# Layer norm by token halves: the norm of one half issued between the matrix products of the other, without stage barriers

**Profiler page.** The page is one execution under the profiler, slowest core; times in us unless marked ns, Lnnn a source line. Parts: engine busy times, 40 slices in busy tenths (PEclk is TensorE's granted clock), DMA queues, the critical chain, the costliest instruction groups (busy, mean ns, idle before and its releaser), DMA issues. The chain is left out here.

```text
span 2804.0 us, 42466 instructions
## 1 busy us (share of the span) xinstructions
PE 2589.1 (92%) x15248; PEld 2071.9 (74%) x15248; DVE 1448.5 (52%) x2183; ACT 1084.9 (39%) x2074; POOL 904.8 (32%) x569
## 2 busy tenths in 40 slices
PE   4899989889979989999999989999999989999898
PEld 2677757668756757778888868888888858877576
DVE  5444766442255642224444447887777762211464
ACT  3331435343144524313333345545445433413452
POOL 3120620134530032204444445555455513320000
PEclk8999999999999999999999989999999999999999
DMA  2311277551323201014444332222222201110510
GB/s 71 44 27 46 106 147 96 31 35 41 42 60 82 39 31 38 29 40 135 146 145 143 127 105 83 90 82 82 81 67 73 79 16 41 34 48 29 106 46 31
DMA packets 246539, 195.88 MB, mean 70 GB/s; under 512 B 108236, under 2 KB 190036, under 8 KB 245394
## 3 DMA queue, kind: packets, MB, share of 16 engines
q1 hardware_dynamic: 246418, 194.22, 28.8%
HBM read 129.43 MB, written 44.04 MB: 62 GB/s over the span
## 5 line engine op out<-in xcount | busy, mean ns | idle before, releaser
L517 PE MATMUL banks<-xn_hi,w_hi 128*128 128x512 f32 x1488 | 599.1, 403 | 24.8 <-DVE xn_lo L703 10.5
L517 PE MATMUL banks<-xn_hi,w_lo 128*128 128x512 f32 x1488 | 588.1, 395 | 0.0
L517 PE MATMUL banks<-xn_lo,w_hi 128*128 128x512 f32 x1488 | 587.5, 395 | 0.0
L517 PEld LDWEIGHTS banks<-xn_hi,w_hi 128*128 128x128 f32 x1488 | 284.6, 191 | 88.2 <-POOL xn_lo L703 15.2
L517 PEld LDWEIGHTS banks<-xn_hi,w_lo 128*128 128x128 f32 x1488 | 284.1, 191 | 61.4
L517 PEld LDWEIGHTS banks<-xn_lo,w_hi 128*128 128x128 f32 x1488 | 285.3, 192 | 56.2
L505 DVE TENSOR_TENSOR w_lo<-banks,w_hi 128x512 fp32r<-128x512 f32 (+4 forms) x164 | 100.8, 624 | 368.0 <-ACT w_hi L497 363.7
L851 POOL TENSOR_TENSOR h_lo<-sgf,h_hi 128x512 fp32r<-128x512 f32 (+1 forms) x94 | 121.0, 1288 | 402.0 <-ACT h_hi L814 402.0
L2078 POOL TENSOR_TENSOR qk_raw<-qk_raw,rms 128x1024 f32<-128x1024 f32 x64 | 160.1, 2502 | 268.4 <-DMA qk_raw<-qk_scratch 255.2
L1678 POOL TENSOR_TENSOR ssq<-ssq,sq 128x512 f32<-128x512 f32 x128 | 165.2, 1290 | 186.6 <-ACT sq L1649 186.6
L1666 DVE TENSOR_SCALAR raw<-banks,cols 128x512 f32<-128x512 f32 x128 | 103.7, 810 | 183.5 <-ACT sq L1649 183.5
(11 more groups left out here) (239 smaller groups left out, 5572.2 us busy)
## 6 DMA issues: line engine op xcount, KB each, us to landing
qk_scratch<-raw SPq DMA_DIRECT2D x64, 512.0 KB, 3.0
qk_raw<-qk_scratch SPq DMA_DIRECT2D x64, 512.0 KB, 3.8
nat<-in_L_ffn_w SPq DMA_DIRECT2D x60, 256.0 KB, 2.6
head_scratch<-stage SPq DMA_DIRECT2D x8, 1024.0 KB, 3.9
st_qs<-st_hi SPq DMA_DIRECT2D x64, 128.0 KB, 2.6
nat<-in_L_attn_Wq SPq DMA_DIRECT2D x32, 256.0 KB, 3.2
nat<-in_L_attn_Wk SPq DMA_DIRECT2D x32, 256.0 KB, 3.4
nat<-in_L_attn_Wv SPq DMA_DIRECT2D x32, 256.0 KB, 3.6
```

What stands on the lines that cost most here:

```text
L517: mm = nc.tensor.matmul(to[half][:, :], w[0:n, j, k * P:(k + 1) * P], r, start=first and k == 0 and x == 0, stop=last and k == len(rows) - ...
```

**Starting point.**

| what | before |
|---|---|
| median of 3 runs (lowest to highest) | 2797.55 us (2797.44 to 2806.64) |
| the profiled execution: its time, its span | 2805.8 us, 2804.0 us |
| TensorE busy | 2589.1 us, 92% of the span |
| VectorE, ScalarE, GpSimd busy | 52%, 39%, 32% |
| TensorE's mean granted clock | 0.965 |

**Task.**

```python
def _layernorm(x, axis=-1, eps=1e-05):
    m = jnp.mean(x, axis=axis, keepdims=True)
    v = jnp.var(x, axis=axis, keepdims=True)
    return (x - m) / jnp.sqrt(v + eps)
...
    xn = _layernorm(x, axis=-1)
    x = x + _L0_attn_ref(xn, ...) + _L0_ffn_ref(xn, ...)
    xn = _layernorm(x, axis=-1)
    x = x + _L1_attn_ref(xn, ...) + _L1_ffn_ref(xn, ...)
...
```

**Modification.** The barriers `start`, `wo0`, `wo1` and `att2` go. The sum over features is done in two steps: GpSimd adds the four tiles of a half, and one product with the matrix of 1/512 gives the mean; VectorE adds the four squared tiles, and four products with one column give the variance with the tokens on partitions (128 x 4 numbers). Root and reciprocal work on these, and four products with the identity spread them over the partitions again. `wo` does all of half 0 and then all of half 1, the norm of half 0 is issued beside the products of half 1, and the norm of half 1 beside the first two pairs of gate and up chunks of half 0 (`pe_up_first`). In the first chunk the products with `xn_hi` come ahead of those with `xn_lo`. Each engine's `xn_lo` tiles are parted by even and odd `k`, in place of by halves. At the start ScalarE turns out the first half before it splits the tables of group numbers, and VectorE does two steps of the table of scales that GpSimd did. The adapter work on GpSimd moves by two feature tiles. The core of the diff:

```diff
-        STAGES = ["start", "up0", "down0", "in0", "att0", "wo0",
-                  "up1", "down1", "in1", "prep1", "att1", "wo1",
-                  "up2", "down2", "qk2", "rms2", "att2",
+        STAGES = ["up0", "down0", "in0", "att0",
+                  "up1", "down1", "in1", "prep1", "att1",
+                  "up2", "down2", "qk2", "rms2",
...
-        def pe_start(pe, s):
+        def pe_start(pe, s, norm):
...
+            for half in range(NH):
+                pe_mean(pe, norm, half)
+            for half in range(NH):
+                pe_var(pe, norm, half)
+                pe_spread_inv(pe, norm, half)
+        def dve_start(dve, norm):
...
+            dve_scales(dve, 0)
             dve_hots(dve)
...
+            dve_scales(dve, 1)
             for half in range(NH):
+                dve_centre(dve, norm, half)
+            for half in range(NH):
+                dve_squares(dve, norm, half)
+                dve_inverse(dve, norm, half)
+                dve_scale_x(dve, norm, half)
+                dve_low_x(dve, norm, half)
+        def act_start(act, s, norm):
+            def evacuate(half):
                 for k in range(KT):
                     n = KT * half + k
                     act.wait_ge(step_a.sem, s.a0 + n + 1)
                     nc.scalar.activation(xT[:, k, at(half)], turn_bank[n % 2][:, :], ACT.Copy).then_inc(out_read.sem, 1)
+            act.wait_ge(cst_in.sem, cst_in.count)
+            nc.scalar.activation(ident16[:, :], ident, ACT.Copy)
+            nc.scalar.activation(mask16[:, :], cst[:, C_MASK:C_MASK + P], ACT.Copy)
+            evacuate(0)
+            act_hots(act)
+            evacuate(1)
+            act_zeros(act)
+            act_squares(act, norm, 0)
+            act_root(act, norm, 0)
+            act_squares(act, norm, 1)
+            act_high_x(act, norm, 0)
+            act_root(act, norm, 1)
+            act_high_x(act, norm, 1)
...
+        def pool_sum(pool, s, half, k):
+            pool.wait_ge(out_read.sem, s.src + KT * half + k + 1)
+            first = xT[:, 0, at(half)]
+            if k > 1:
+                pool.wait_ge(ln_sums.sem, s.s0 + (KT - 1) * half + k - 1)
+                first = s.sum[:, half, :]
+            nc.gpsimd.tensor_tensor(s.sum[:, half, :], first, xT[:, k, at(half)], ALU.add).then_inc(ln_sums.sem, 1)
+        def pe_mean(pe, s, half):
+            pe.wait_ge(ln_sums.sem, s.s0 + (KT - 1) * (half + 1))
+            nc.tensor.matmul(acc[1][half][:, :], cst[:, C_MEAN:C_MEAN + P], s.sum[:, half, :], start=True, stop=True)\
+              .then_inc(step_a.sem, 1)
+        def dve_centre(dve, s, half):
+            dve.wait_ge(step_a.sem, ln_turn(s, "mean", half))
+            for k in range(KT):
+                nc.vector.tensor_tensor(s.cen[:, k, at(half)], xT[:, k, at(half)], acc[1][half][:, :], ALU.subtract)\
                   .then_inc(step_b.sem, 1)
...
+        def act_squares(act, s, half):
+            if half:
+                act.wait_ge(step_a.sem, ln_turn(s, "var", 0))
             for k in range(KT):
...
+                act.wait_ge(step_b.sem, s.b0 + KT * half + k + 1)
+                nc.scalar.activation(s.sq[:, k, :], s.cen[:, k, at(half)], ACT.Square).then_inc(step_c.sem, 1)
+        def dve_squares(dve, s, half):
+            for k in range(1, KT):
+                dve.wait_ge(step_c.sem, s.c0 + (KT + 1) * half + k + 1)
+                if k > 1:
+                    dve.wait_ge(step_d.sem, s.d0 + 2 * KT * half + k - 1)
+                nc.vector.tensor_tensor(s.sq[:, 0, :], s.sq[:, 0, :], s.sq[:, k, :], ALU.add).then_inc(step_d.sem, 1)
+        def pe_var(pe, s, half):
+            pe.wait_ge(step_d.sem, s.d0 + 2 * KT * half + KT - 1)
+            for tt in range(TTS):
+                mm = nc.tensor.matmul(acc[1][half][:, tt:tt + 1], s.sq[:, 0, tt * P:(tt + 1) * P], cst[:, C_MEAN:C_MEAN + 1],
+                                      start=True, stop=True)
+            mm.then_inc(step_a.sem, 1)
+        def act_root(act, s, half):
+            act.wait_ge(step_a.sem, ln_turn(s, "var", half))
+            nc.scalar.activation(ln_rows[:, half, :], acc[1][half][:, 0:TTS], ACT.Sqrt, bias=eps[:, 0:1]).then_inc(step_c.sem, 1)
+        def dve_inverse(dve, s, half):
+            dve.wait_ge(step_c.sem, s.c0 + (KT + 1) * (half + 1))
+            nc.vector.reciprocal(ln_rows[:, half, :], ln_rows[:, half, :]).then_inc(step_d.sem, 1)
+        def pe_spread_inv(pe, s, half):
+            pe.wait_ge(step_d.sem, s.d0 + 2 * KT * half + KT)
+            for tt in range(TTS):
+                mm = nc.tensor.matmul(acc[1][half][:, tt * P:(tt + 1) * P], ln_rows[:, half, tt:tt + 1].broadcast_to([P, P]),
+                                      ident, start=True, stop=True)
+            mm.then_inc(step_a.sem, 1)
+        def dve_scale_x(dve, s, half):
+            dve.wait_ge(step_a.sem, ln_turn(s, "spread", half))
+            for k in range(KT):
+                nc.vector.tensor_tensor(s.cen[:, k, at(half)], s.cen[:, k, at(half)], acc[1][half][:, :], ALU.mult)\
+                  .then_inc(step_d.sem, 1)
+        def act_high_x(act, s, half):
+            for k in range(KT):
+                act.wait_ge(step_d.sem, s.d0 + 2 * KT * half + KT + k + 1)
+                nc.scalar.activation(xn_hi[:, k, at(half)], s.cen[:, k, at(half)], ACT.Copy).then_inc(step_e.sem, 1)
+        def low_x(eng, e, s, half, k):
+            eng.wait_ge(step_e.sem, s.e0 + KT * half + k + 1)
+            e.tensor_tensor(xn_lo[:, k, at(half)], s.cen[:, k, at(half)], xn_hi[:, k, at(half)].bitcast(F32), ALU.subtract)\
+             .then_inc(xn_done[k % 2].sem, 1)
+        def dve_low_x(dve, s, half):
+            for k in range(0, KT, 2):
+                low_x(dve, nc.vector, s, half, k)
+        def pool_low_x(pool, s, half):
+            for k in range(1, KT, 2):
+                low_x(pool, nc.gpsimd, s, half, k)
+        def pe_xn(pe, s, half, k):
+            pe.wait_ge(xn_done[k % 2].sem, s.xn0[k % 2] + KT // 2 * half + k // 2 + 1)
+        def pe_close(pe, s, up, work):
+            def ahead(j):
+                pe_up_ahead(pe, up, j, j, j // 2)
+            for part in range(2):
+                work(0, part)
+            pe_mean(pe, s, 0)
+            ahead(0)
+            for part in range(2):
+                work(1, part)
+            ahead(1)
+            for part in range(2):
+                work(2, part)
+            pe_var(pe, s, 0)
+            ahead(2)
+            work(3, 0)
+            pe_spread_inv(pe, s, 0)
+            work(3, 1)
+        def act_close(act, s, up):
+            nc.scalar.activation(ln_spare[:, 0:1], eps[:, 0:1], ACT.Sqrt)
+            act_hi(act, up, 0, 0, ALL)
+            act_squares(act, s, 0)
+            act_hi(act, up, 1, 1, ALL)
+            act_root(act, s, 0)
+            act_hi(act, up, 2, 2, ALL)
+            act_high_x(act, s, 0)
+        def dve_close(dve, s, up, evacuate):
+            evacuate(0)
+            dve_centre(dve, s, 0)
+            evacuate(1)
+            dve_squares(dve, s, 0)
+            dve_lo(dve, up, 0, 0, ALL)
+            dve_lo(dve, up, 1, 1, ALL)
+            evacuate(2)
+            dve_inverse(dve, s, 0)
+            dve_lo(dve, up, 2, 2, ALL)
+            dve_scale_x(dve, s, 0)
+            low_x(dve, nc.vector, s, 0, 0)
+            evacuate(3)
+            low_x(dve, nc.vector, s, 0, 2)
+        def pool_close(pool, s):
+            for k in range(1, KT):
+                pool_sum(pool, s, 0, k)
+            for k in range(1, KT - 1):
+                pool_sum(pool, s, 1, k)
+            pool_low_x(pool, s, 0)
+            pool_sum(pool, s, 1, KT - 1)
...
+        def pe_up_half_first(pe, s, i, half):
+            to = acc[i % 2][half]
+            pe.wait_ge(lo.sem, s.lo0 + i + 1)
+            for x, (w, r) in enumerate(((w_hi, xn_hi), (w_lo, xn_hi), (w_hi, xn_lo))):
+                for k in range(KT):
+                    if x == 0:
+                        pe.wait_ge(step_e.sem, s.norm.e0 + KT * half + k + 1)
+                    if x == 2:
+                        pe_xn(pe, s.norm, half, k)
+                    mm = nc.tensor.matmul(to[:, :], w[:, i, k * P:(k + 1) * P], r[:, k, at(half)], start=k == 0 and x == 0,
+                                          stop=k == KT - 1 and x == 2)
+            mm.then_inc((half0, used)[half].sem, 1)
+        def pe_up_first(pe, s):
+            pe_up_ahead(pe, s, 3, 3, 1)
+            pe_up_half_first(pe, s, 0, 0)
+            pe_mean(pe, s.norm, 1)
+            pe.wait_ge(lo.sem, s.lo0 + 2)
+            pe_up_half(pe, s, 1, 0)
+            pe.wait_ge(lo.sem, s.lo0 + 3)
+            pe.wait_ge(gate_read.sem, s.gate0 + 1)
+            pe_up_half(pe, s, 2, 0)
+            pe_var(pe, s.norm, 1)
+            pe.wait_ge(lo.sem, s.lo0 + 4)
+            pe.wait_ge(up_read.sem, s.up0 + 1)
+            pe_up_half(pe, s, 3, 0, range(KT // 2))
+            pe_spread_inv(pe, s.norm, 1)
+            pe_up_half(pe, s, 3, 0, range(KT // 2, KT))
```

(190 more changed lines are left out.)

281 lines of the change are left out of this document (116 added, 165 removed).

**Effect.** Run time went down by 1.3%.

The changed kernel takes 2763.24 us (median of 4 runs, 2760.79 to 2764.24), against 2798.6 us (median of 4) for the kernel before: the ratio is 0.9866 with a 95% interval of 0.9846 to 0.9886. The forecast was 2735 us with 2715 to 2760, so the direction was right and the gain too large: 62 us were forecast, 35 us came. The kernel before varies more than the changed one: in later runs it had medians of 2804.8 us (13 runs) and 2807.0 us (7 runs), and its profiled execution took 2805.8 us.

A forecast was written before the change was run, and what follows sets the result against it. TensorE was taken to bound the kernel where the change acts, with each norm a serial chain; three norms giving 55 us and the start some 7, together 62, led to 2735 us, range 2715 to 2760.

The forecast's parts named there:

- the overlap: Norms of layers 1 to 3: each half's chain fits beside the other half's products; 18.5 us gained per norm, together 55.
- the start: Start of the launch: ScalarE's tables leave the chain, VectorE drops two reciprocals, adds six sums; dequantization ends some 7 us earlier.
- The price of a norm: Each of three norms costs about 13.5 us in place of 32: 8.4 us of TensorE's work and some 5 of waits.
- the 16 us of sums: Layer 3's norm before the change: 16 float32 products of 0.88 us on TensorE, read as 16 of the norm's 32 us.
- The feared starvation: Second half's chain starves TensorE, 96 products at the lower clock: a norm costs 37 us, time about 2812; slower 0.02.

**Why the prediction was right about the overlap and wrong about the start.**

**The main cause of the gain is the overlap, as forecast.** The forecast was that the chain of one half's norm fits beside the other half's products, so that each of the three norms between layers costs 13.5 us in place of 32 and gives 18.5. From the first product of `wo` in layer 1 to the turn of up's eighth chunk, a stretch with the same products, the kernel before took 80.2 us (528.6 to 608.8) and the changed one 61.7 (534.3 to 596.0): 18.5 us less; the same stretch gave 16.9 us in layer 2 and 17.6 in layer 3. Over the whole stages the three norms give 16.1, 16.6 and 17.2 us, 49.9 us in place of 55. That it is the overlap, and not the smaller sums and reciprocals alone, was shown by leaving the new arithmetic and putting the norms back behind barriers: that kernel took 2808.5 us, 0.28% more than the kernel before. Its TensorE waited 6.4 and 7.9 us for VectorE in layer 1's norm. In its trace the three stages gave 3.8 us in place of 49.9, and its start lost the 5.2 us that the changed kernel loses there too.

**The price of a norm came out near the forecast, in other shares.** In layer 3 TensorE's own instructions for the norm took 6.9 us (8.4 forecast) and its waits 3.3 (some 5 forecast); the twelve products of the first chunk of each half, which follow the splitting of the norm's result, took 3.0 us more than at the full pace of 0.227 us, their waits left out. That is 13.2 us, where 13.5 were forecast. In the price before, the 16 us of sums are right as a reading (8.83 and 7.03 us), but 16 products of 0.88 us are 14.1: the first block ran at a granted clock of 0.80, the second at 1.00.

**Inside the overlap the smaller sums do count.** With the means of layers 1 to 3 as four products each again, beside the other half, the three stages took 9.6 us more than in the changed kernel, of 16 us of added products (the whole kernel 2774.1 us in place of 2763.2). Once the chain is hidden, TensorE's own instructions are what is left, and most of what it is given there shows in these stages. What the overlap gives with the old sums of squares and the wide reciprocals was not tried.

**A small part came back at a barrier.** Layer 1 gave 18.5 us up to its eighth chunk and 16.1 at its end. The change moves the adapter work on GpSimd later by two feature tiles, and the barrier behind up then waits for GpSimd. TensorE's waits after the change, between 700 and 710 us (engine and line, what it waited for, us in total, times, longest):

```profile
PE banks L446 <- POOLq L377: 3.6, 1, 3.6
PE banks L446 <- DVE w_lo L510: 1.9, 1, 1.9
```

In the kernel before the wait at that barrier was 1.2 us. That the shifted work is the reason is read from the trace and wasn't tried by itself. In layer 2 the wait at that barrier was 1.2 us in both kernels.

**The step that failed is the start.** The forecast was that ScalarE's tables leave the chain, that VectorE drops two reciprocals and adds six sums, and that the first product of up thus comes 7 us earlier. It came 5.2 us later (71.7 against 66.5 us), a miss of 12 us. With the old start and the new norms the first product came at 66.2 us again and the kernel took 2756.0 us, where the changed one took 2763.2. The sum counted VectorE's own instructions, at durations that they had while GpSimd stood still, and put three things at nothing.

First, with the barrier gone GpSimd's additions run beside VectorE's table work, and the two slow each other: the same instruction on 104 x 1376 numbers took 1.82 us in place of 0.94, another 2.60 in place of 1.59, and the centring began at 36.2 us. With these sums on TensorE, which has nothing else to do there, the durations were the old ones again, the centring began at 30.6 us, and the first product came 5.7 us earlier than in the changed kernel. The Trainium skill, SBUF — State Buffer, section "SBUF: two separate sides", says that VectorE and GpSimd share one pair of ports as an exclusive lock, which a VectorE instruction needs if it has two inputs in SBUF or runs in a two-port mode. The trace agrees as far as it goes: the slowed instructions have two inputs in SBUF or combine one with a scalar (in which mode these run, the trace doesn't show), while the centring, with one input in PSUM, kept its pace of 0.61 us beside a GpSimd conversion at 36.4 us. The same clash comes again behind the scaling, where the change lets both engines make low parts (`xn_lo`) of the same half at once. VectorE's low parts of the first half, in the kernel before, with GpSimd idle, and after, half as many and beside GpSimd's:

```profile
50.14 2.48 DVE L703 TENSOR_TENSOR xn_lo<-cen,xn_hi 128x512 fp32r<-128x512 f32 x4
50.30 3.12 DVE L778 TENSOR_TENSOR xn_lo<-cen,xn_hi 128x512 fp32r<-128x512 f32 x2
```

Second, with tokens on partitions the norm goes from VectorE to TensorE and ScalarE and back twice for each half, and at the start each trip left VectorE idle for 2.2 us, 8.9 us in all, where it had been idle for 3.6 us in the kernel before. From the first centring to the first step of the dequantization VectorE took 29.4 us (36.24 to 65.65), before 25.1 (34.33 to 59.42). The reciprocals fell from 6.7 to 0.4 us and the scaling from 7.5 to 5.0, but the idle time grew by 5.3, the six sums took 4.6 and the four low parts 6.2 in place of 2.5. With the second half centred during the first half's trip, and its squares added ahead of low parts, the first product came 3.9 us earlier.

Third, VectorE took over two steps of the table of scales, 1.65 us each with GpSimd idle, and the second stands directly ahead of the centring. This, and the low parts, are read from the trace and weren't tried by themselves.

With the sums on TensorE and the other order together the first product came at 62.3 us and the kernel took 2748.5 us, 14.8 us below the changed kernel in the medians, 9.3 of them at the start in the trace. Against the first product of the kernel before that is 4.2 us earlier, not the 7 that were forecast: the two repairs more than undo the loss, and no run reached the last 2.8 us.

**The feared starvation did not come.** The rival was that the second half's chain starves TensorE and that 96 products run at the lower clock. In layer 3 TensorE waits 3.3 us in all, and the granted clock of the stretch is 0.96, where the norm of the kernel before had 0.83.

**The base was low.** The forecast subtracted from 2797.55 us, the median of three runs. Later runs of the same kernel had medians of 2804.8 and 2807.0 us. In the profiled executions 43.1 us are gained, which is the 49.9 of the norms less 5.2 at the start and less 1.6 elsewhere. So of the 27 us by which the gain in the medians (35) stays below the forecast (62), 12 are the start, 5 the norms, 1.6 the other stages, and 8 the difference between the medians and the profiled executions.

**What to carry to other kernels.**

A serial norm between two matrix stages is worth hiding before it is worth shortening: shorter sums alone gave 3.8 us over three norms here, and with the overlap they gave 49.9; inside it TensorE's shorter sums counted, by some 10 us of their 16 (the means alone). When a barrier goes, price every instruction again by the neighbours it will have: the same VectorE work took about twice as long beside GpSimd. And a reduction that is made small by sending it through other engines is paid in round trips, 2.2 us each here, which the order of issue has to fill with the other half's work.

**What was not expected of the hardware.**

VectorE and GpSimd slowed each other in both directions: GpSimd's addition of two 128 x 512 tiles, 1.29 us beside TensorE's products, took up to 2.60 us at the start. And the loop of attention 2, whose instructions did not change up to its last group, took between 599.7 and 615.1 us in the profiled executions, in part by the length of a few steps in which TensorE waits for split weights (8.1 us between 1600 and 2200 us in the shortest, 17.2 in the longest): differences of 5 us in the whole time say little here without the stages of the trace.
